# Head of a graph-attention kernel: the product of two weight matrices in split slices, ahead of the layer norm and behind the query projection

### What is the reference?

```python
h = jnp.maximum(_layernorm(x, axis=-1), 0.0)           # x 4096x512
q = h @ Wq.T + bq
k = key @ Wk.T + bk                                    # key, value 4096x512
v = value @ Wv.T + bv
scores = jnp.einsum('nd,md->nm', q, k) / scale         # scale = 4096 ** 0.5
adj_scores = scores * adj_matrix
adj_scores = jnp.where(jnp.abs(adj_scores) < 1e-05, -1000000000.0, adj_scores)
prob = jax.nn.softmax(adj_scores, axis=-1)
x = x + (jnp.einsum('nm,md->nd', prob, v) @ Wm.T + bm)
```

### Which lines change?

`UNSPLIT = 3` becomes `WHOLE = 2`: slices 0, 1 and 3 are now split, slice 2 alone is multiplied unsplit. The weights of slices 0 and 1 are loaded ahead of all four tiles of x, those of slice 3 behind Wq, and vecs ahead of Wk. TensorE has no warm-up products; it does slices 0 and 1, three of the four blocks of slice 2, the transposes, the fourth block of slice 2, the query projection, then slice 3, then the fold of Wk. VectorE makes the low parts of slices 0 and 1 ahead of the statistics of x. The split of the finished product (`m_hi`, `m_lo`) moves behind that of the queries, and the high part of piece 1 behind it. Slice 1 borrows the slot of Wk's first two slices, and a new semaphore `m_used` guards both slots.

```diff
-UNSPLIT = 3
+WHOLE = 2
-WEIGHT_SPLITS = [(i, k) for k in range(UNSPLIT, KC) for i in (WM, WV)] + [(i, k) for i in (WQ, WK) for k in range(KC)]
+WEIGHT_SPLITS = [(i, k) for k in range(WHOLE) for i in (WM, WV)] + [(WQ, k) for k in range(KC)]
+WEIGHT_SPLITS += [(i, KC - 1) for i in (WM, WV)] + [(WK, k) for k in range(KC)]
-WARM_UP = 8
...
-            slot, at = (0, i) if i in (WM, WV) else ((1 if i == WQ else 3) + k // 2, k % 2)
+            slot, at = ((3 if k == 1 else 0), i) if i in (WM, WV) else ((1 if i == WQ else 3) + k // 2, k % 2)
...
-                for k in range(2):
+                for k in range(WHOLE):
                     load_weight(WM, k)
                     load_weight(WV, k)
-                    load_x(2 * k)
-                    load_x(2 * k + 1)
-                for k in range(2, KC):
-                    load_weight(WM, k)
-                    load_weight(WV, k)
-                for i in (WQ, WK):
-                    for k in range(KC):
-                        load_weight(i, k)
+                for t in range(T):
+                    load_x(t)
+                load_weight(WM, WHOLE)
+                load_weight(WV, WHOLE)
+                for k in range(KC):
+                    load_weight(WQ, k)
+                load_weight(WM, KC - 1)
+                load_weight(WV, KC - 1)
                 sp.dma_start(vecs[:, :, :].rearrange("p v k -> p (v k)"), vecs_in).then_inc(vecs_here, 16)
+                for k in range(KC):
+                    load_weight(WK, k)
...
-                def m_product(k):
-                    for d in range(KC):
+                def m_product(k, ds):
+                    for d in ds:
                         cut = slice(d * P, (d + 1) * P)
-                        if k < UNSPLIT:
+                        if k == WHOLE:
...
-                            nc.tensor.matmul(bank(4 + d), raw_weight(WV, k)[:, cut], raw_weight(WM, k), start=k == 0, stop=False)
+                            nc.tensor.matmul(bank(4 + d), raw_weight(WV, k)[:, cut], raw_weight(WM, k), start=False, stop=False)
...
-                                         False, k == KC - 1)
+                                         k == 0, k == KC - 1)
                             if k == KC - 1:
                                 last.then_inc(m_ready, 1)
-
-                pe.wait_ge(ones_ready, 1)
-                for _ in range(WARM_UP):
-                    nc.tensor.matmul(bank(3)[:, 0:P], ones[:, :], ones[:, :], start=True, stop=True)
-                for k in range(KC - 1):
-                    m_product(k)
+                            elif d == KC - 1:
+                                last.then_inc(m_used, 1)
+
+                for k in range(WHOLE):
+                    m_product(k, range(KC))
+                m_product(WHOLE, range(KC - 1))
                 pe.wait_ge(ident_ready, 1)
                 (transposes of x)
-                m_product(KC - 1)
+
+                m_product(WHOLE, (KC - 1,))
                 (query projection)
+                m_product(KC - 1, range(KC))
+
                 (fold of Wk; now waits for ones_ready in its third slice)
...
                 def weight_to_hi(i, k):
                     act.wait_ge(head_in[i][k], 16)
+                    if i in (WM, WV) and k == KC - 1:
+                        act.wait_ge(m_used, 1)
+                    elif i == WK and k < 2:
+                        act.wait_ge(m_used, 2)
...
                 weight_to_hi(WQ, 2)
                 weight_to_hi(WQ, 3)
-                for d in range(KC):
-                    act.wait_ge(m_ready, d + 1)
-                    nc.scalar.activation(m_parts[:, d, 0, :], bank(4 + d), ACT.Copy).then_inc(m_hi, 1)
+                weight_to_hi(WM, KC - 1)
+                weight_to_hi(WV, KC - 1)
                 for k in range(KC):
                     weight_to_hi(WK, k)
                 piece_to_hi(0)
-                piece_to_hi(1)
                 (high parts of the queries)
+                for d in range(KC):
+                    act.wait_ge(m_ready, d + 1)
+                    nc.scalar.activation(m_parts[:, d, 0, :], bank(4 + d), ACT.Copy).then_inc(m_hi, 1)
+                piece_to_hi(1)
...
+                for k in range(WHOLE):
+                    weight_to_lo(WM, k)
+                    weight_to_lo(WV, k)
                 for t in range(T):
                     dve.wait_ge(x_in[t], 16)
                     link(nc.vector.bn_stats(bn[:, t, :], rows[:, 0, t, :]))
```

More of the change, by code:

```diff
@@ L91, in build @@
         h_turned, h_hi, h_lo = sem("h_turned"), sem("h_hi"), sem("h_lo")
-        m_ready, m_hi, m_lo = sem("m_ready"), sem("m_hi"), sem("m_lo")
+        m_used, m_ready, m_hi, m_lo = sem("m_used"), sem("m_ready"), sem("m_hi"), sem("m_lo")
         q_ready, q_hi, q_lo = sem("q_ready"), sem("q_hi"), sem("q_lo")
@@ L270, in _ @@
                         pe.wait_ge(c_parts, 1)
+                        pe.wait_ge(ones_ready, 1)
                         nc.tensor.matmul(bank(3), ones[:, :], row_bc[:, :], start=True, stop=True).then_inc(c_row, 1)
@@ L413, in prob_hi @@
                     nc.scalar.activation(slot_of(g, 0), pair_of(g), ACT.Copy).then_inc(p_hi, 1)
-                for k in range(UNSPLIT, KC):
+                for k in range(WHOLE):
                     weight_to_hi(WM, k)
@@ L518, in _ @@
                                             ALU.subtract, ALU.mult).then_inc(normed, 1)
-                for k in range(UNSPLIT, KC):
-                    weight_to_lo(WM, k)
-                    weight_to_lo(WV, k)
                 weight_to_lo(WQ, 0)
@@ L530, in _ @@
                 weight_to_lo(WQ, 3)
-                for d in range(KC):
-                    dve.wait_ge(m_hi, d + 1)
-                    less_hi(m_parts[:, d, 1, :], m_lo, bank(4 + d), m_parts[:, d, 0, :])
+                weight_to_lo(WM, KC - 1)
+                weight_to_lo(WV, KC - 1)
                 for k in range(KC):
@@ L543, in _ @@
                                                    in1=turned[:, o, 0, :].bitcast(F32), op0=ALU.add, op1=ALU.subtract).then_inc(q_lo, 1)
+                for d in range(KC):
+                    dve.wait_ge(m_hi, d + 1)
+                    less_hi(m_parts[:, d, 1, :], m_lo, bank(4 + d), m_parts[:, d, 0, :])
                 link(nc.vector.tensor_scalar(row_bc[:, :], bank(0), vecs[:, 1, 0:1], bq_bk[:, :], ALU.mult, ALU.add))
```

### Where does the old version spend its time?

The page is one execution under the profiler, slowest core; times in us unless marked ns, Lnnn a source line. Parts: engine busy times, 40 slices in busy tenths (PEclk is TensorE's granted clock), DMA queues, the critical chain, the costliest instruction groups (busy, mean ns, idle before and its releaser), DMA issues.

```text
span 260.0 us, 2723 instructions; the slowest of 8 cores (236.4 to 260.0 us)
## 1 busy us (share of the span) xinstructions
PE 253.8 (98%) x1008; PEld 204.5 (79%) x1008; DVE 194.0 (75%) x214; ACT 132.7 (51%) x146; POOL 1.8 (1%) x9
## 2 busy tenths in 40 slices
PE   8799999999999999999999999999999999999994
PEld 6248887888788888888888888888888878888883
DVE  0575949453587777777877896999949899999724
ACT  1036752716666666666657979775412965200300
POOL 2000000000000000000000000000000000000000
PEclk9878888888888888888888888899999999999999
DMA  6999860252607363726253031242422070000004
GB/s 155 314 337 317 224 232 0 81 149 96 235 15 252 127 219 120 229 97 241 84 190 133 0 110 54 82 161 83 138 107 81 1 242 3 0 0 3 0 0 161
DMA packets 10045, 32.95 MB, mean 127 GB/s; under 512 B 1200, under 2 KB 1200, under 8 KB 9008
## 3 DMA queue, kind: packets, MB, share of 16 engines
q1 hardware_dynamic: 10032, 32.78, 38.2%
HBM read 31.73 MB, written 1.05 MB: 126 GB/s over the span
## 4 chain that ended last, share of the span: by engine, by line
PE 94%; DMA 3%; DVE 1%; SPq 1%; issue 0%; DVEq 0%
PE duo L217 55%; PE solo L217 33%; PE solo L228 4%; DMA scores<-weights 3%; DVE rows L754 1%; PE duo L247 1%; SPq L162 0%; PE solo L308 0%; PE duo L271 0%; SPq L165 0%; PE solo L358 0%; PE solo L293 0%; PE solo L299 0%; PE duo L293 0%; PE duo L299 0%
## 5 line engine op out<-in xcount | busy, mean ns | idle before, releaser
L217 PE MATMUL duo<-hq,parts 128*128 128x512 f32 x480 | 128.4, 430 | 0.0
L217 PEld LDWEIGHTS duo<-hq,parts 128*128 128x128 f32 x480 | 103.2, 215 | 21.4 <-issue 0.6
L217 PE MATMUL solo<-turned,parts 128*128 128x512 f32 x192 | 49.8, 411 | 0.0
L217 PEld LDWEIGHTS solo<-turned,parts 128*128 128x128 f32 x192 | 38.6, 201 | 8.5 <-issue 0.6
L490 DVE TENSOR_TENSOR parts<-raw,parts 128x1024 fp32r<-128x1024 f32 x32 | 38.9, 1217 | 0.0
L574 DVE TENSOR_TENSOR scores<-duo,rows 128x1024 f32<-128x1024 f32 x16 | 19.6, 1224 | 24.5 <-PE duo L217 24.4
L217 PE MATMUL solo<-hq,parts 128*128 128x512 f32 x144 | 36.0, 395 | 0.0
L391 ACT ACTIVATE duo<-row_bc 128x1024 f32<-128x1024 f32 x16 | 16.4, 1028 | 35.3 <-DVE scores L574 35.3
L386 ACT ACTIVATE parts<-raw 128x1024 fp32r<-128x1024 f32 x32 | 33.2, 1047 | 0.0
L217 PEld LDWEIGHTS solo<-hq,parts 128*128 128x128 f32 x144 | 27.2, 190 | 5.9 <-DVE solo L634 0.4
L403 ACT ACTIVATE scores<-scores 128x1024 f32<-128x1024 f32 x16 | 16.8, 1051 | 7.7 <-DVE scores L608 7.6
(11 more groups left out here) (88 smaller groups left out, 168.5 us busy)
## 6 DMA issues: line engine op xcount, KB each, us to landing
raw<-stream SPq DMA_DIRECT2D x32, 512.0 KB, 3.6
rows<-adj_chunks SPq DMA_DIRECT2D x8, 1024.0 KB, 5.9
scores<-weights SPq DMA_DIRECT2D x16, 256.0 KB, 8.2
rows<-x SPq DMA_DIRECT2D x4, 256.0 KB, 6.5
rows<-x SPq DMA_DIRECT2D x1, 1024.0 KB, 7.7
out<-rows SPq DMA_DIRECT2D x4, 256.0 KB, 2.2
out_bias<-bm SPq DMA_DIRECT2D x1, 256.0 KB, 14.1
vecs<-vecs_in SPq DMA_DIRECT2D x1, 6.0 KB, 10.0
```

The source lines that it names most:

```text
L217: last = nc.tensor.matmul(to, w(a), m(b), start=start and n == 0, stop=stop and n == len(PARTS) - 1, skip_group_check=seeds)
```

### How long did it take before?

| | before |
|---|---|
| time, median of 3 runs | 261.77 us (261.3 to 262.78) |
| profiled execution, its time | 261.77 us |
| profiled execution, span of the slowest core (core 2) | 260.0 us |
| spans of cores 0, 1, 6, 7 | 236.7, 237.0, 237.9, 236.4 us (mean granted clock 0.998 to 1.0) |
| spans of cores 2, 3, 4, 5 | 260.0, 258.6, 259.4, 258.8 us (0.88 to 0.884) |
| PE busy on core 2 | 253.8 us, 98% of the span |
| DVE, ACT busy on core 2 | 194.0 us, 132.7 us |

### Faster or slower?

New time over old: 0.921, so faster.

The changed kernel takes 240.83 us against 261.79 us of the kernel before, a ratio of 0.921 (95% interval 0.9182 to 0.9237). It is 21 us faster, where 1.4 us were forecast. One execution of the changed kernel, out of ten for which span and clock are known core by core, took 261.79 us; the interval leaves it out, but it belongs to the explanation, because the granted clock of the cores is what differs in it.

The account below looks back on a forecast made before the run. TensorE was taken to set the pace in the head of the four slowest cores; the fold of Wk would come at 36.0 us instead of 37.69, 1.7 us earlier, about 1.4 us arriving at the end: 260.4 us, range 258.7 to 262.2.

Parts of the forecast that it names:

- All gained at 0.81: Head: the whole 1.7 us is gained at a granted clock of 0.81, so about 1.4 us should arrive at the end.
- Slice 3 behind the query projection "gains nothing": Head: slice 3 (3.15 us) moves behind the query projection but stays on TensorE's path, so the move gains nothing.
- The transposes end at 19.2 us instead of 21.93: Head, core 2: slice 0 ends about 10.8, then slice 1 3.15, three blocks about 3.2, transposes 2.1 us.
- filling the DMA wait: Head: the gain's source; slice 0 starts at about 6.4 us, once its weights, there by 4.47, are rounded and subtracted.
- A slow start without warm-up products, about 3.5 us at half clock: Start of slice 0: some 3.5 us at half clock expected, as core 2 shows at 12 us; slice 0 ends about 10.8.
- VectorE normalizes later, "which doesn't bind": Head: four subtractions ahead of the statistics make VectorE normalize x about 1.1 us later, by 17.8, without holding up TensorE.
- Gain in the head of 1.7 us: Head: the fold of Wk comes at 36.0 us instead of 37.69, 1.7 us earlier; less on the other throttled cores.
- The strongest way to be slower: Head: longer or renewed half clock, transposes past 22 us, 1.05 us extra; about 263.3 us; slower by over 0.5%: 0.11.

### Why was the prediction wrong?

**The main cause.** With f32 products in the first two slices of the weights' product, some pair of cores ran at a reduced TensorE clock in every execution, and about half to nine tenths of all pairs did; the change made these slices from split fp32r products, and with them it seldom happens. In the kernel before, every one of 43 executions had at least one pair of cores with a mean granted clock near 0.88 or below, and in its profile the clock of two pairs fell to 0.81 of full speed in the head and stayed there for about 160 us; after the change it was 1 execution of 10. A reduced core does 234 matmuls where another does 270, and 160 us x (1 - 234/270) = 21.3 us, close to the measured gain of 21.0 us (261.79 to 240.83). What shows that it is the kind of product: with the changed kernel kept as it is, its waits and its work on ScalarE and VectorE included, and only the products of slices 0 and 1 made from the f32 weights, the time went back to 263.57 us with a reduced pair in 10 of 10 executions (35 of 40 pairs). With fp32r products stretched by a fourth term to 9.4 us, the f32 ones taking 9.2 us, it was 5 of 32 pairs. The f32 products make it likely, but it can come without those of slices 0 and 1: with warm-up products put back ahead of the split slices 4 of 16 pairs were reduced, and in the profile the clock fell between 11 and 12.5 us, ahead of the first f32 product of weights.

**"All gained at 0.81": the step that failed.** The prediction took the granted clock of 0.81 on four cores as given, like the speed of an engine, and summed the head at that speed. It valued the replacement of f32 by split products by its length alone (3.15 us against an estimated 4.2 us for a slice). The clock was in the main an effect of these very products. The profile had the hints, but no proof: the reduction began at about 10 us, inside the unsplit slices, on four cores only, and cores with the same program at the full clock ended 22 us earlier. A reduction that begins at a certain stage, and costs 22 us where the change is worth 1, belonged in the prediction as a rival with a chance of its own; the range went down only to 258.7 us.

The Trainium skill, in "TensorE: Matmul & The Clock Gate", Part 1, tells of a peak-current limiter that takes a die to 13/16 of the clock some 5 to 20 us after dense matmuls start on its third core, and that all-zero or all-ones operands do not trip. The level (0.81 in the windows) and the moment agree with these runs, where the clock fell some 5 to 12 us after a core's first product of weights. Zeros and ones were not tried, so the difference between f32 and fp32r products is only akin to that last point. That the limiter takes the whole die and holds while the load lasts does not agree: here it took pairs of cores, such as 2 and 3 alone, and left them after about 160 us, with TensorE as busy as before; and dense matmuls on all eight cores left 39 of 40 pairs of the changed kernel at the full clock.

**Slice 3 behind the query projection "gains nothing".** Right. With it back ahead of the queries, and no pair reduced, the kernel took 239.71 to 242.25 us, like the change with 240.52 to 242.68. Behind them it even leaves a gap that the prediction did not have: TensorE waits 0.43 us on every core for ScalarE's part of the queries' input, a wait that slice 3 covers when it stands there.

**The transposes end at 19.2 us instead of 21.93.** The new time was about right, the old one misled. The forecast let the transposes begin at 17.1 us (19.2 less 2.1), and they began at 15.8 to 17.5 us on the eight cores. But the 19.83 us at which they began before was that of core 2, whose granted clock fell to 0.81 and for some 3.5 us to 0.50 ahead of them. At the full clock, on core 0, they began at 16.76 us before the change and at 16.68 us after it, so filling the DMA wait won nothing there.

**A slow start without warm-up products, about 3.5 us at half clock.** Right in kind, and the forecast start of slice 0 (6.4 us) was right too: it was 5.7 to 6.5 us on the eight cores. Slices 0 and 1 took 7.1 to 8.1 us there, against 5.5 us for twice the 2.75 us of a split slice at the full rate, so the slow start cost 1.6 to 2.6 us. On core 1 of the changed kernel a split matmul's record took 573 to 763 ns (median 628) in the first 3 us and 388 to 395 ns (median 389) from 10 us on. The clock column shows 1.00 in both stretches, so this slowness is seen in the durations alone:

```profile
L220 PE MATMUL solo<-parts x7: 573/628/763, 6.0 to 8.7; 128*128 128x512 f32 x7
...
L220 PE MATMUL solo<-parts x14: 388/389/395, 9.8 to 12.7; 128*128 128x512 f32 x14
```

The windows of the same core count 5 matmuls from 6 to 8 us and 10 from 10 to 12 us. That is half the rate, as 1.2 GHz stands to 2.4; that it is the clock is argued from this rate, as the granted clock does not show it.

**VectorE normalizes later, "which doesn't bind".** Wrong on core 1, the longest of the changed kernel's profile, and right on the other seven. On core 1 x was normalized from 16.85 to 18.77 us, forecast by 17.8, and TensorE waited 0.18 us for it before the transposes: the chain of waits goes through the loads of x and VectorE. On core 0 it goes through the slices. This is core 1:

```profile
2.57 8.54 DMA rows<-x
...
16.85 0.56 DVE rows L533
17.41 0.14 issue
17.54 1.63 PE duo L250 x13
```

**Gain in the head of 1.7 us.** At the full clock it was a loss: the fold of Wk began at about 33.97 us instead of 32.14 on core 0 (the query projection 1.35 us earlier, 0.46 us longer, slice 3 of about 2.72 us behind it), and the spans of full-clock cores rose by about 1 us on average. The change is faster for the clock alone.

**The strongest way to be slower** (the cold array, or a fall to half clock in a gap between slices, pushes the transposes past 22 us) did not happen in the changed kernel: its core 1 stood idle for 1.42 us ahead of slice 2 and kept a granted clock of 1.00. In another run it did. With the warm-up products put back, TensorE stood idle for 3.1 us there on cores 1 and 5, their granted clock was near 0.5 for about 3.5 us from 14.7 and 15.5 us on, and they ended 2.6 to 2.8 us later than cores 0 and 4, which shared the reduction but not this.

What stays open: whether the warm-up products and the length of the stretch add to the chance of a reduction. With the warm-up products put back into the changed kernel it was 4 of 16 pairs instead of 1 of 40; without them the kernel before had 21 of 44 against 33 of 52 beside it; with the fourth term 5 of 32. All three point the same way, but the executions are few, and one comparison does not: the changed kernel with slices 0 and 1 unsplit had no warm-up products and 42 of 48 pairs reduced, against 54 of 68 of the kernel before beside it. Slice 2 was made of f32 products in every kernel, so what it adds is not known. Why f32 products make the reduction likely is not shown either: the runs hold no measurement of current. Whether it is the operands' bits rather than the kind of matmul was not tried.

### What carries over to other kernels?

Before the stages of a kernel are summed, look at the span and granted clock of each core: if some cores run the same program 22 us slower at 0.88, find the stage in which their clock falls and ask what the change does to it. In this kernel two slices of f32 products, 9.2 us of TensorE's time, came with a reduction that cost 21 us on what runs after them, in every execution; with three fp32r products on split operands in their place it came in 1 of 10. Where times fall on two levels, as 240 and 262 us here, count executions and cores at each level; a median between them tells nothing.

### What did the runs show of the hardware?

- The reduced clock comes on pairs of cores, (0,1), (2,3), (4,5), (6,7), in every one of the 104 executions of all these kernels, in combinations from none to all four pairs.
- In the profiled executions it begins in the head: at 9.5 to 10.5 us in the kernel before, 11 to 12.5 us in the changed kernel with warm-up products (there during or just behind split fp32r products), 13 to 15.5 us with slices 0 and 1 unsplit, 12 to 16 us with f32 products and the later start, about 16 us in the kernel before without warm-up products, about 18 us with four fp32r terms. In these profiles a pair that passed the head at the full clock kept it; on core 0 of the changed kernel TensorE was busy for 214.7 of the 215 us from 20 us on.
- In the profiles its length barely depends on its start: about 10 to 170 us in the kernel before, and 18.3 to 177.3 us on core 1 with four fp32r terms, while TensorE was busy throughout:

```profile
18.00:19.00 1.00, 1.00 (x11) 1.00 (x9) 0.00 (x0) 0.00 (x0) 0.00 (x0) 0.87 0.93 325
...
176.00:177.00 1.00, 1.00 (x5) 0.86 (x4) 1.00 (x2) 0.00 (x0) 0.00 (x0) 0.81 0.00 0
177.00:178.00 1.00, 1.00 (x5) 0.80 (x5) 1.00 (x2) 0.00 (x0) 0.00 (x0) 0.94 0.00 0
```

- Four executions, of three kernels, took 273.94 to 276.81 us. Their slowest pairs had a mean clock of 0.812 to 0.825, so there the reduction must have lasted for nearly the whole span. Two of them had one more pair in between: a mean clock of 0.92 with 253 us, and 0.845 with 266 us, so its length is not always about 160 us. No trace of such an execution was taken.
- In the kernel before, the 48 matmuls of the query projection took 12.60 us at a granted clock of 0.81 (core 2) and 10.88 us at 1.00 (core 0): a factor of 1.16, not the 1.23 of the clocks.
